# Embedding lookup with a small MLP on one core: columns of the next field a phase earlier, digits in three phases, the low part ahead of the picks

## The chip, the cores and the metric

One core of a Trainium2 chip. The time is device microseconds of one execution; of several timed executions the median is taken.

## The reference

```python
dense_out = jnp.maximum(dense_x @ w1 + b1, 0.0) @ w2 + b2            # (2048, 64)
emb = jax.vmap(lambda t, idx: t[idx], in_axes=(0, 1), out_axes=1)(tables, sparse_x)
interaction = jnp.concatenate([emb.reshape(2048, 26 * 64), dense_out], axis=1)
logits = jnp.maximum(interaction @ tw1 + tb1, 0.0) @ tw2 + tb2
return sigmoid(logits)                                               # (2048, 1)
```

There are 2048 rows, 13 dense inputs, 26 sparse fields with tables of 12,500 rows by 64 float32, 16 hidden units at the top.

## The kernel before, in words

The 26 fields are computed in two ways. Sixteen are **gathered**: GpSimd issues 256 indirect DMAs (L418, 128 rows each), VectorE transposes the rows in 32 chunks (`turn_chunk`, L710), TensorE multiplies each chunk with its part of tw1 and adds it into `hidden_ps` (`add_chunk`, L886). The last four chunks are held back and added into another bank (`add_held`, L874). VectorE joins the two at the end (L787), before it sums both sides (L792).

Ten fields are **looked up** without a gather. The whole table of such a field is loaded (SyncE, two fields ahead), VectorE transposes it (`turn_table`, L656), TensorE projects it to 16 units per row (`project`, L833, for a table's end L827). The projected table then stands in the role of weights, and a 0/1 matrix of columns, made from the indices, selects rows of it by matmul (`look_up`, L852). A table has 12 whole groups of 1024 rows and an end (L864). Since the columns are a step function (a sigmoid with a steep slope, ScalarE, `make_onehot`, L446), the weights are differences of neighbouring groups. These are formed by VectorE: `take` transposes them out of PSUM (L662), `difference` subtracts (L670). They are then split in a high and a low part for the float32r matmuls: ScalarE rounds the high part (`high`, L467), VectorE subtracts it for the low part (`low`, L683), so each group costs two matmuls per bank of 512 columns, in four banks. After a field's last group VectorE `pick`s from each bank (L694, four of them): it compares a digit `h` of the index with the partition and keeps the matching part of the looked-up sums.

**Phases.** A field has seven phases, six of two whole groups each and one for the end; ten fields make 70 phases, m = 7 s + i. In phase m TensorE projects for phase m + 2, adds a waiting chunk, and does the look-ups of phase m (two groups, four banks, two parts: 16 matmuls of 128x512). VectorE in its loop turns the table of phase m + 3, takes out and subtracts phase m + 2, does the extra work of that phase (digits, keys, sums, chunks) and then the low part of m + 2. Its picks of field s stood between take and difference in the field's last phase (i = 6). ScalarE in phase m made one matrix of columns for phase m + 1, then the high part of m + 2, then the other matrix; in phase 5 (where phase 6 has no whole groups) it made no columns, and the first two of the next field came in phase 6, one ahead of the high part and one behind it. There are three buffers of columns, so matrix w waits for the look-up of w - 3 (`bank_done`). The bank of the next field's first look-up waits for its pick (`picked_ready`).

Every engine runs its list in order. Who goes first is written out by hand in the loops. Only the chunks are placed by a planner at build time (L88 to L103), which steps through the phases with estimated durations (`FIRST_PHASE, PHASE, LAST_PHASE, ADD`) and puts a chunk in a phase when its gather should have landed (`ISSUED, GATHER, LANDS`).

**Digits.** From the indices VectorE makes four digits per field and row: KEY, NONE, HH and E1. For the first field the key digit is made at once (`lookup_digits(0, 1)`) and spread by TensorE (L809); for the other fields all of them came in phase 0 (`lookup_digits(1, 10)` L569 to L585, `whole_h` L589 to L591, `other_digits` L595 to L603), with one transpose of all four (L603, `digitsT`). ScalarE stores them to HBM in phase 1 (L493), and SyncE and ScalarE load them back broadcast to all partitions: the key digit as `row_bc` (L320), E1 as `e_bc` (L347), HH as `h_bc` (L320). From `row_bc` come the keys of a field (`make_key`, L621, phases 4 and 5 of the field before), from `e_bc` the columns of the table's end (`make_last_columns`, L639). The row indices of the gathers other than the first 16 came in phase 1 (`index_rows`, L554 to L556).

At the start TensorE does 54 matmuls of ones (`run_up`, L803) while the first loads are under way.

Of the kernel before, what the change touches and what calls it, by code (L numbers as in the profile page):

```python
# [5 lines left out]
def embedding_mlp_kernel(nc, dense_x, sparse_x, tables, w1, b1, w2, b2, tw1, tb1, tw2, tb2, out):  # L6
# [27 lines left out]
    P = 128  # L34
# [6 lines left out]
    DMA = 16  # L41
# [46 lines left out]
    DENSE_PHASE = 2  # L88
    SIDE_CLOSED = PHASES - 2
    FIRST_PHASE, PHASE, LAST_PHASE, ADD, ISSUED, GATHER, LANDS = 13.5, 4.9, 1.9, 0.45, 4.3, 1.272, 4.3  # L90
# [40 lines left out]
    with ctx:  # L131
        def sb(name, shape, dt=f32):
            return ctx.enter_context(nc.sbuf_tensor(name, shape, dt))
# [60 lines left out]
        digitsT = sb("digitsT", [P, LOOKED_UP * 2 * SUB], f16)  # L194
# [26 lines left out]
        result = picked_sum[0:QS, 3 * BANK:4 * BANK]  # L221

# [35 lines left out]
        digits_stored = sem("digits_stored")  # L258
# [31 lines left out]
        picked_added = sem("picked_added")  # L290
        held_summed = sem("held_summed")
# [8 lines left out]
        RUN_UP = 54  # L300
        STORE_PHASE = 1
        ROWS_PHASE = 2
        SUM_PHASES = (0, 1)
        LAST_COLUMNS_PHASE = 3
        KEY_PHASES = (4, 5)
# [19 lines left out]
        def _(sp):  # L325
# [40 lines left out]
            sp.wait_ge(digits_stored, DMA)  # L366
# [57 lines left out]
        def _(act):  # L424
# [57 lines left out]
            for m in range(PHASES):  # L482
                s, i = divmod(m + 1, FIELD_PHASES)
                made = [s * WHOLE + PAIR * i + k for k in range(PAIR)] if m + 1 < PHASES and i < PAIRED else []
                if made:
                    make_onehot(made[0])
                if m + LEAD < PHASES:
                    high(m + LEAD)
                for w in made[1:]:
                    make_onehot(w)  # L490
                if m == STORE_PHASE:
                    act.wait_ge(digits_turned, 1)
                    act.dma_start(digits_dram.rearrange("s k (p j) -> p (s k) j", p=P),  # L493
                                  digitsT[:, :].rearrange("p (k j) -> p k j", j=SUB)).then_inc(digits_stored, DMA)
                if m == ROWS_PHASE:
                    act.wait_ge(digits_stored, DMA)
# [19 lines left out]

            act.wait_ge(head_weights, fill(HEAD_WEIGHTS))
# [6 lines left out]
        def _(dve):  # L524
# [68 lines left out]
            def other_digits():  # L593

                dve.tensor_scalar(beyond[:, :, :], local[:, :, :], float(WHOLE * GROUP_ROWS), None, ALU.is_ge)  # L595
                dve.tensor_scalar(e_i, local[:, :, :], SUB - 1, None, ALU.bitwise_and)
                link(dve.tensor_scalar(h_end, local[:, :, :], 5, H - 1, ALU.logical_shift_right, ALU.bitwise_and))
                link(dve.tensor_tensor(h_apart[:, :, :], h_end, h_whole[:, :, :], ALU.subtract))
                link(dve.tensor_tensor(h_moved[:, :, :], h_apart[:, :, :], beyond[:, :, :], ALU.mult))
                dve.tensor_tensor(digits[:, :, HH, :], h_moved[:, :, :], h_whole[:, :, :], ALU.add)  # L600
                link(dve.scalar_tensor_tensor(digits[:, :, E1, :], e_i, 1.0, beyond[:, :, :], ALU.add, ALU.mult))
                dve.wait_ge(digits_zeroed, 1)
                dve.transpose(digitsT[:, :], digits[:, :, :, :].rearrange("p s k t -> p (s k t)")).then_inc(digits_turned, 1)  # L603
# [129 lines left out]
            turn_table(1)  # L733
            take(1)
# [4 lines left out]
            for m in range(PHASES):  # L739
# [5 lines left out]
                if i == PAIRED and s < LOOKED_UP - 1:  # L745
                    for n in range(BANKS):
                        pick(s, n)
                if m + LEAD < PHASES:
                    difference(m + LEAD)
                if m == 0:  # L750
                    lookup_digits(1, LOOKED_UP)
                    whole_h()
                    other_digits()
                if m == 1:
                    index_rows(slice(1, TILES), TILES - 1,
                               sparse_sb[:, :].rearrange("p (t f) -> p t f", f=F)[:, 1:TILES, 0:GATHERED])
                    other_constants()
# [14 lines left out]
                if s + 1 < LOOKED_UP and i in KEY_PHASES:  # L772
                    for q in range(2 * (i - KEY_PHASES[0]), 2 * (i - KEY_PHASES[0]) + 2):
                        make_key(s + 1, q)
# [4 lines left out]
            for n in range(BANKS):  # L779
                pick(LOOKED_UP - 1, n)  # L780
# [6 lines left out]
            dve.tensor_tensor(second_side[:, last_cols], held_ps[0:UNITS, 0:P], second_side[:, last_cols], ALU.add)               .then_inc(held_summed, 1)  # L787
            dve.wait_ge(picked_added, BANKS)
            for cols in END_COLS:
                if cols.stop == BANK:  # L790
                    dve.wait_ge(held_summed, 1)
                dve.tensor_tensor(both_sides[:, cols], hidden_ps[0:UNITS, cols], second_side[:, cols], ALU.add)                   .then_inc(sides_summed, 1)  # L792

        @block.tensor
        def _(pe):
# [3 lines left out]
            def run_up():  # L799

                pe.wait_ge(ones16_ready, 1)
                for _ in range(RUN_UP):
                    pe.matmul(looked_ps[BANKS - 1][:, 0:P], ones16[:, :], ones16[:, :], start=True, stop=True)  # L803
# [64 lines left out]
            def add_held(n):  # L868

                tg, pair = CHUNKS[n]  # L870
                pe.wait_ge(embT_ready, n + 1)
                for k, f in enumerate(PAIRS[pair]):
                    for d in range(DBLKS):
                        last = pe.matmul(held_ps[0:UNITS, 0:P], w_bd[:, f * DBLKS + d, :], embT[:, n % TURNED, d, k, :],  # L874
                                         start=n == HELD[0] and k == 0 and d == 0,
                                         stop=n == HELD[-1] and k == len(PAIRS[pair]) - 1 and d == DBLKS - 1)
                last.then_inc(chunk_added, 1)
# [114 lines left out]
```

## Time and profile before

| | us |
|---|---|
| median of 3 timed runs | 389.87 (387.9 to 391.39) |
| the profiled execution's own time | 388.03 |
| span of its instructions, first to last | 386.0 |
| outside the span | 2.03 |
| mean granted TensorE clock | 0.967 of full speed |

All rows below are of this one profiled execution. Times in them are microseconds from the start of the span; in a row of a timeline the first number is when an instruction (or a merged run of `xN` like ones) began, the second how long it lasted, and the bracket at the end how long its engine had been idle and what ended that.

### The profile page before, as it was taken

The page shows a single profiled execution, that of the slowest core. Times are in us where ns is not written, and L with a number is a line of the kernel's source. Part 1 is how long each engine was busy: PE and PEld are TensorE (multiplying, and loading weights), DVE is VectorE, ACT ScalarE, POOL GpSimd, SP SyncE. Part 2 cuts the span into 40 slices and gives each one's busy share as a digit, 9 for nine tenths or more (in the row PEclk, how much of TensorE's full clock was granted, in tenths as well). Part 3 has the DMA queues.
Part 4 walks back from the last instruction along what each step waited for, and adds up shares of the span by engine and source line. Part 5 has one row for each costly group of instructions (what it writes and reads, how often), then busy time and mean ns, then how long its engine had stood idle before and what let it go on. Part 6 is the DMA issues. An engine that isn't in the chain of part 4 may idle for free.

```text
span 386.0 us, 5388 instructions
## 1 busy us (share of the span) xinstructions
PE 353.5 (92%) x1904; PEld 239.9 (62%) x1904; DVE 252.2 (65%) x492; ACT 264.8 (69%) x215; POOL 253.4 (66%) x270
## 2 busy tenths in 40 slices
PE   7686997997999799989979997999899799979996
PEld 6354755674777477557747774775577467746762
DVE  8389556567855865785678558557856776476631
ACT  3565848974984797398739847883977397659811
POOL 7743777777777777777777777777777777720000
PEclk9698999999999999989999998999899989999999
DMA  8994979429735943892397359537923973320000
GB/s 208 168 355 76 232 125 345 81 26 277 243 25 113 310 123 27 202 317 27 33 291 222 28 98 320 130 25 192 325 32 26 281 239 47 34 15 0 2 0 1
DMA packets 67239, 54.26 MB, mean 141 GB/s; under 512 B 19978, under 2 KB 63114, under 8 KB 67214
## 3 DMA queue, kind: packets, MB, share of 16 engines
q1 hardware_dynamic: 54860, 44.81, 36.6%
q0 software_dynamic: 8192, 8.40, 20.5%
q10 hardware_dynamic: 4162, 0.72, 0.9%
q8 instruction: 15, 0.25, 0.3%
q14 instruction: 10, 0.08, 0.1%
HBM read 53.74 MB, written 0.17 MB: 140 GB/s over the span
## 4 chain that ended last, share of the span: by engine, by line
PE 77%; DVE 9%; ACT 6%; SPq 3%; issue 2%; DMA 2%; ACTq 0%; DVEq 0%
PE looked_ps L852 55%; PE projected_ps L833 13%; DVE picked L694 5%; ACT onehot L446 4%; PE hidden_ps L886 3%; DMA table_end<-in_L_rec_tables 2%; SPq L315 2%; PE projected_ps L827 1%; ACT parts L467 1%; PE projected_ps L874 1%; SPq L362 1%; DVE diff L670 1%; PE hidden_ps L924 1%; DVE own L662 1%; PE looked_ps L864 1%
## 5 line engine op out<-in xcount | busy, mean ns | idle before, releaser
L418 POOL DMA_INDIRECT emb<-in_L_rec_tables,row_index x256 | 250.1, 977 | 87.5 <-issue 77.4
L852 PE MATMUL looked_ps<-onehot,parts 128*128 128x512 f32 x960 | 249.5, 410 | 22.0 <-ACT onehot L446 18.0
L446 ACT ACTIVATE onehot<-key,bias 128x2048 fp32r<-128x2048 int16 (+1 forms) x123 | 235.7, 1955 | 21.4 <-PE looked_ps L852 19.8
L852 PEld LDWEIGHTS looked_ps<-onehot,parts 128*128 128x128 f32 x960 | 177.2, 192 | 87.0 <-ACT onehot L446 25.1
L467 ACT ACTIVATE parts<-diff 128x256 fp32r<-128x256 f32 x60 | 24.6, 410 | 77.3 <-DVE diff L670 75.2
L656 DVE STREAM_TRANSPOSE tableT<-table 128x1024 f32<-128x1024 f32 x60 | 74.2, 1236 | 1.0 <-DMA table_end<-in_L_rec_tables 0.7
L833 PE MATMUL projected_ps<-tableT,w_bd 128*64 128x256 f32 x480 | 68.7, 409 | 5.3 <-DVE tableT L656 5.3
L662 DVE STREAM_TRANSPOSE own<-projected_ps 128x256 f32<-128x256 f32 x60 | 26.3, 438 | 68.2 <-PE projected_ps L833 68.0
L833 PEld LDWEIGHTS projected_ps<-tableT,w_bd 128*64 128x64 f32 x480 | 30.5, 142 | 38.0 <-issue 23.6
L683 DVE TENSOR_TENSOR parts<-diff,parts 128x256 fp32r<-128x256 f32 x60 | 24.9, 415 | 19.9 <-ACT parts L467 19.9
L694 DVE SCALAR_TENSOR_TENSOR picked<-h_bc,part_f,looked_ps 128x512 f32<-128x512 f16 x36 | 24.5, 743 | 7.4 <-PE looked_ps L864 7.2
L670 DVE TENSOR_TENSOR diff<-own 128x256 f32<-128x256 f32 x60 | 25.7, 428 | 1.8
L710 DVE STREAM_TRANSPOSE embT<-emb 128x512 f32<-128x512 f32 x32 | 22.0, 697 | 1.7 <-PE hidden_ps L886 1.7
L700 DVE TENSOR_TENSOR picked_sum<-picked_sum,picked 128x512 f32<-128x512 f32 x32 | 20.6, 683 | 0.0
L678 DVE TENSOR_TENSOR parts<-projected_ps,parts 32x128 fp32r<-32x128 f32 x20 | 5.6, 282 | 21.9 <-ACT parts L463 21.8
L886 PE MATMUL hidden_ps<-embT,w_bd 128*64 128x128 f32 x224 | 17.1, 276 | 0.0
L886 PEld LDWEIGHTS hidden_ps<-embT,w_bd 128*64 128x64 f32 x224 | 13.3, 137 | 3.6 <-issue 0.4
L621 DVE TENSOR_SCALAR key<-row_bc,part_key 128x512 int16<-128x512 int16 x40 | 14.2, 391 | 1.8 <-ACT row_bc L441 1.7
L508 ACT ACTIVATE picked_sum<-picked_sum 64x256 f32<-64x256 f32 x2 | 0.7, 408 | 11.5 <-DVE picked_sum L792 11.5
L639 DVE TENSOR_SCALAR last_columns<-e_bc,part_j 128x1024 fp32r<-128x1024 f16 x10 | 7.5, 746 | 0.0
L864 PE MATMUL looked_ps<-last_columns,parts 64*128 64x512 f32 x40 | 7.3, 445 | 0.0
L827 PEld LDWEIGHTS projected_ps<-w_bd,tableT 128*32 128x32 f32 x80 | 4.8, 109 | 3.8 <-issue 3.5
(104 smaller groups left out, 80.8 us busy)
## 6 DMA issues: line engine op xcount, KB each, us to landing
table<-in_L_rec_tables SPq DMA_DIRECT2D x9, 3072.0 KB
h_bc<-digits_dram SPq DMA_DIRECT2D x10, 512.0 KB, 6.9
emb<-in_L_rec_tables,row_index POOLq DMA_INDIRECT x256, 3.7
row_bc<-digits_dram SPq DMA_DIRECT2D x8, 512.0 KB, 5.1
e_bc<-digits_dram SPq DMA_DIRECT2D x20, 128.0 KB, 4.9
table<-in_L_rec_tables SPq DMA_DIRECT2D x1, 1536.0 KB
table<-in_L_rec_tables SPq DMA_DIRECT2D x1, 1024.0 KB, 7.7
table<-in_L_rec_tables SPq DMA_DIRECT2D x1, 512.0 KB, 3.9
```

The lines of the kernel that those rows point to most:

```text
L418: pool.indirect_dma_start(out=emb[:, tg % BUFFERS, f, t4 * D:(t4 + 1) * D], out_offset=None, in_=rows_v, in_offset=bass.IndirectOffsetOnAx ...
L446: act.activation(onehot[:, (s * WHOLE + g) % SLOTS, cols], key[:, s % 2, cols], ACT.Sigmoid, bias=bias[:, g:g + 1], scale=-STEEP).then_inc ...
L467: act.activation(parts[:, m % PART_SLOTS, 0, :], diff[:, pairs(m) % 2, :], ACT.Copy).then_inc(high_ready, 1)
L656: dve.transpose(turned, rows).then_inc(tableT_ready, 1)
L662: dve.transpose(own[:, 1 + PAIR * i:1 + PAIR * (i + 1), :].rearrange("p g (r h) -> p (g r) h", r=RUN), projected_ps[m % 2][:, 0:PAIR * P]. ...
L670: dve.tensor_tensor(diff[:, pairs(m) % 2, :].rearrange("p (g n) -> p g n", g=PAIR), own[:, 1 + PAIR * i:1 + PAIR * (i + 1), :], own[:, PAI ...
L683: dve.tensor_tensor(parts[:, m % PART_SLOTS, 1, :], diff[:, pairs(m) % 2, :], parts[:, m % PART_SLOTS, 0, :], ALU.subtract)\
L694: dve.scalar_tensor_tensor((picked if s else picked_sum)[:, cols], h_bc[:, s % 2, q, :], part_f[:, 1:2], looked_ps[q][:, :], ALU.is_equal, ...
L710: dve.transpose(embT[:, n % TURNED, :, 0:len(fields), :].rearrange("p d e (t j) -> p d (e t) j", j=SUB), rows.rearrange("p e (t d i) -> p ...
L833: last = pe.matmul(projected_ps[m % 2][b * UNITS:(b + 1) * UNITS, 0:PAIR * P], w_bd[:, (GATHERED + s) * DBLKS + d, :], turned[:, d, b, :, ...
L852: last = pe.matmul(looked_ps[q][:, :], parts[:, m % PART_SLOTS, part, k * P:(k + 1) * P], onehot[:, (s * WHOLE + g) % SLOTS, q * BANK:(q + ...
L886: last = pe.matmul(hidden(k, slice(tg * P, (tg + 1) * P)), w_bd[:, f * DBLKS + d, :], embT[:, n % TURNED, d, k, :], start=False, stop=False)
```

## The change

1. Columns of phase m + 1 are made in phase m as before where both have whole groups; the first two of the next field are made in phase 5 instead of 6 (one ahead of phase 5's high part, one behind it). For that the keys of a field move to phases 3 and 4 (for field 1 they stay at 4 and 5), the end's columns to phase 2 (field 0: still 5).
2. In a field's last phase VectorE does difference and low part first and the four picks at the phase's end.
3. The digits are spread out: `index_rows` and `lookup_digits(1, 10)` stand before phase 0 (ahead of `take(1)`), phase 0 keeps `whole_h` and transposes KEY and NONE alone, phase 1 has the first part of the other digits, phase 2 their end and the transpose of HH and E1. Two stores instead of one, in phases 0 and 2; the load of field 1's rows in phase 1. `other_constants` moves to phase 3, the dense part one phase later.
4. At the start ScalarE takes the four keys' rows two by two, and makes the first high part after the second bank's columns instead of after the first's. The run-up is 15 matmuls of 512 columns instead of 54 of 128.
5. The held chunks put the two fields of a pair in two halves of the bank's partitions, so at the end one more copy (ScalarE) and one more add (VectorE) join the halves.
6. The planner's constants change; with the new ones its loop puts every chunk in the same phase as with the old, with the same four held.

```diff
-    DENSE_PHASE = 2
+    DENSE_PHASE = 3
-    FIRST_PHASE, PHASE, LAST_PHASE, ADD, ISSUED, GATHER, LANDS = 13.5, 4.9, 1.9, 0.45, 4.3, 1.272, 4.3
+    FIRST_PHASE, PHASE, LAST_PHASE, ADD, ISSUED, GATHER, LANDS = 13.0, 4.95, 1.8, 0.43, 5.0, 1.276, 4.5
...
-        RUN_UP = 54
-        STORE_PHASE = 1
-        ROWS_PHASE = 2
+        RUN_UP = 15
+        STORE_PHASES = (0, 2)
+        ROWS_PHASE = 1
         SUM_PHASES = (0, 1)
-        LAST_COLUMNS_PHASE = 3
-        KEY_PHASES = (4, 5)
+        LAST_COLUMNS_PHASE = 2
+        KEY_PHASES = (3, 4)
+        FIRST_KEY_PHASES = (4, 5)
...
             for n, q in enumerate(ORDER):
-                if n == 0:
-                    take_key(0)
-                    take_key(1)
-                elif n < BANKS - 1:
-                    take_key(n + 1)
+                if n < 2:
+                    take_key(2 * n)
+                    take_key(2 * n + 1)
                 act.wait_ge(key_ready, n + 1)
                 columns_of(0, slice(q * BANK, (q + 1) * BANK), first_columns if n < BANKS - 1 else onehot_ready)
-                if n == 0:
+                if n == 1:
                     high(0)
...
             for m in range(PHASES):
-                s, i = divmod(m + 1, FIELD_PHASES)
-                made = [s * WHOLE + PAIR * i + k for k in range(PAIR)] if m + 1 < PHASES and i < PAIRED else []
+                s, i = divmod(m, FIELD_PHASES)
+                first = s * WHOLE + PAIR * (i + 1)
+                made = [first + k for k in range(PAIR)] if i < PAIRED and first < LOOKED_UP * WHOLE else []
                 if made:
                     make_onehot(made[0])
                 if m + LEAD < PHASES:
                     high(m + LEAD)
                 for w in made[1:]:
                     make_onehot(w)
...
+            act.wait_ge(chunk_added, len(CHUNKS))
+            act.activation(held_second[:, :], held_ps[UNITS:SIDES * UNITS, 0:P], ACT.Copy).then_inc(held_taken, 1)
             act.wait_ge(head_weights, fill(HEAD_WEIGHTS))
...
             low(0)
             turn_table(1)
+            index_rows(slice(1, TILES), TILES - 1,
+                       sparse_sb[:, :].rearrange("p (t f) -> p t f", f=F)[:, 1:TILES, 0:GATHERED])
+            lookup_digits(1, LOOKED_UP)
             take(1)
...
-                if i == PAIRED and s < LOOKED_UP - 1:
-                    for n in range(BANKS):
-                        pick(s, n)
                 if m + LEAD < PHASES:
                     difference(m + LEAD)
                 if m == 0:
-                    lookup_digits(1, LOOKED_UP)
+                    turn_digits(0)
                     whole_h()
+                if m == 1:
                     other_digits()
-                if m == 1:
-                    index_rows(slice(1, TILES), TILES - 1,
-                               sparse_sb[:, :].rearrange("p (t f) -> p t f", f=F)[:, 1:TILES, 0:GATHERED])
+                if m == 2:
+                    end_digits()
+                    turn_digits(1)
+                if m == 3:
                     other_constants()
...
                 if m + LEAD < PHASES:
                     low(m + LEAD)
-            for n in range(BANKS):
-                pick(LOOKED_UP - 1, n)
+                if i == PAIRED:
+                    for n in range(BANKS):
+                        pick(s, n)
...
-                for k, f in enumerate(PAIRS[pair]):
-                    for d in range(DBLKS):
-                        last = pe.matmul(held_ps[0:UNITS, 0:P], w_bd[:, f * DBLKS + d, :], embT[:, n % TURNED, d, k, :],
-                                         start=n == HELD[0] and k == 0 and d == 0,
+                for d in range(DBLKS):
+                    for k, f in enumerate(PAIRS[pair]):
+                        last = pe.matmul(held_ps[k * UNITS:(k + 1) * UNITS, 0:P], w_bd[:, f * DBLKS + d, :], embT[:, n % TURNED, d, k, :],
+                                         start=n == HELD[0] and d == 0, stop=n == HELD[-1] and d == DBLKS - 1)
```

## Rows read from the trace of the kernel before

**Rows 1.** The page: granted TensorE clock in tenths, 40 slices of 9.65 us.

```profile
PEclk9698999999999999989999998999899989999999
```

**Rows 2.** What PE waited for: us in total, times, longest us.

```profile
PE looked_ps L852 <- ACT onehot L446: 18.0, 9, 2.0
PE projected_ps L833 <- DVE tableT L656: 5.3, 3, 3.3
```

**Rows 3.** Timeline around the end of field 1, VectorE and ScalarE.

```profile
85.72 2.01 ACT L446 ACTIVATE onehot<-key,bias 128x2048 fp32r<-128x2048 int16 x1
...
89.14 0.45 DVE L662 STREAM_TRANSPOSE own<-projected_ps 128x256 f32<-128x256 f32 x1 [1.87 <-PE projected_ps L833]
89.63 2.72 DVE L694 SCALAR_TENSOR_TENSOR picked<-h_bc,part_f,looked_ps 128x512 f32<-128x512 f16 x4
...
92.27 0.42 DVE L670 TENSOR_TENSOR diff<-own 128x256 f32<-128x256 f32 x1
...
92.78 0.42 ACT L467 ACTIVATE parts<-diff 128x256 fp32r<-128x256 f32 x1 [5.05 <-DVE diff L670]
93.11 3.89 ACT L446 ACTIVATE onehot<-key,bias 128x2048 fp32r<-128x2048 int16 x2
93.23 0.42 DVE L683 TENSOR_TENSOR parts<-diff,parts 128x256 fp32r<-128x256 f32 x1 [0.54 <-ACT parts L467]
```

**Rows 4.** Timeline of VectorE around the end of field 2, where a chunk is added.

```profile
124.13 0.45 DVE L662 STREAM_TRANSPOSE own<-projected_ps 128x256 f32<-128x256 f32 x1 [1.77 <-PE projected_ps L833]
125.08 2.72 DVE L694 SCALAR_TENSOR_TENSOR picked<-h_bc,part_f,looked_ps 128x512 f32<-128x512 f16 x4 [0.50 <-PE looked_ps L864]
```

**Rows 5.** The chain that ended last, in order of time: start us, us, what.

```profile
95.15 2.11 PE looked_ps L852 x8
97.26 1.01 PE projected_ps L833 x8
...
165.19 2.85 PE looked_ps L852 x8
168.03 1.86 PE projected_ps L833 x8
...
308.59 2.90 PE looked_ps L852 x8
311.49 1.82 PE projected_ps L833 x8
```

**Rows 6.** Stretch behind field 3's end: busy us, then granted clock, DMA share, GB/s.

```profile
167.00:169.00 2.00, 2.00 (x9) 0.97 (x9) 1.62 (x2) 2.00 (x3) 1.39 (x3) 0.50 1.09 381
```

**Rows 7.** Timeline from the second take to phase 2's look-ups.

```profile
19.09 0.45 DVE L662 STREAM_TRANSPOSE own<-projected_ps 128x256 f32<-128x256 f32 x1 [4.63 <-PE projected_ps L833]
...
22.20 1.25 DVE L656 STREAM_TRANSPOSE tableT<-table 128x1024 f32<-128x1024 f32 x1 [0.74 <-DMA table_end<-in_L_rec_tables]
...
23.81 0.42 DVE L670 TENSOR_TENSOR diff<-own 128x256 f32<-128x256 f32 x1
...
29.68 0.85 DVE L603 STREAM_TRANSPOSE digitsT<-digits 128x640 f16<-128x640 f16 x1
30.45 0.38 DVE L683 TENSOR_TENSOR parts<-diff,parts 128x256 fp32r<-128x256 f32 x1
...
32.04 1.08 PE L833 MATMUL projected_ps<-tableT,w_bd 128*64 128x256 f32 x8 [3.29 <-DVE tableT L656]
...
33.05 5.52 PE L852 MATMUL looked_ps<-onehot,parts 128*128 128x512 f32 x16
```

**Rows 8.** DMA issues: count, KB each, median us from issue to landing.

```profile
h_bc<-digits_dram SPq DMA_DIRECT2D x10, 512.0 KB, 6.9
```

**Rows 9.** The same chain: a chunk in mid-kernel, a held one, the last adds.

```profile
103.18 0.44 PE hidden_ps L886 x8
...
377.07 0.87 PE projected_ps L874 x8
...
379.68 1.73 PE hidden_ps L924 x4
```

More of the change, by code:

```diff
@@ L193, in embedding_mlp_kernel @@
         digits = sb("digits", [P, LOOKED_UP, DIGITS, TILES], f16)
-        digitsT = sb("digitsT", [P, LOOKED_UP * 2 * SUB], f16)
+        digitsT = sb("digitsT", [P, 2, LOOKED_UP * SUB], f16)
         e_bc = sb("e_bc", [P, BANKS_HALF * BANK], f16)
@@ L221, in embedding_mlp_kernel @@
         result = picked_sum[0:QS, 3 * BANK:4 * BANK]
+        held_second = both_sides[:, LAST_TG * P:BANK]
         hidden_ps = pb("hidden_ps")
@@ L257, in embedding_mlp_kernel @@
         digits_turned = sem("digits_turned")
-        digits_stored = sem("digits_stored")
+        digits_stored = [sem(f"digits_stored{k}") for k in range(2)]
         rows_loaded = sem("rows_loaded")
@@ L290, in embedding_mlp_kernel @@
         picked_added = sem("picked_added")
+        held_taken = sem("held_taken")
         held_summed = sem("held_summed")
@@ L365, in _ @@
             load_table(1)
-            sp.wait_ge(digits_stored, DMA)
+            for stored_digits in digits_stored:
+                sp.wait_ge(stored_digits, DMA)
             load_ends(0)
@@ L490, in _ @@
                     make_onehot(w)
[L491 to L494, printed above, removed]
+                if m in STORE_PHASES:
+                    k = STORE_PHASES.index(m)
+                    act.wait_ge(digits_turned, k + 1)
+                    act.dma_start(digits_dram.rearrange("s k (p j) -> p s k j", p=P)[:, :, k, :],
+                                  digitsT[:, k, :].rearrange("p (s j) -> p s j", j=SUB)).then_inc(digits_stored[k], DMA)
                 if m == ROWS_PHASE:
-                    act.wait_ge(digits_stored, DMA)
+                    act.wait_ge(digits_stored[0], DMA)
                     load_digits(act, 1, 0, row_bc[:, :, :].bitcast(f16), rows_loaded)
@@ L599, in other_digits, with end_digits, turn_digits @@
                 link(dve.tensor_tensor(h_moved[:, :, :], h_apart[:, :, :], beyond[:, :, :], ALU.mult))
-                dve.tensor_tensor(digits[:, :, HH, :], h_moved[:, :, :], h_whole[:, :, :], ALU.add)
+            def end_digits():
+                link(dve.tensor_tensor(digits[:, :, HH, :], h_moved[:, :, :], h_whole[:, :, :], ALU.add))
                 link(dve.scalar_tensor_tensor(digits[:, :, E1, :], e_i, 1.0, beyond[:, :, :], ALU.add, ALU.mult))
+            def turn_digits(k):
                 dve.wait_ge(digits_zeroed, 1)
-                dve.transpose(digitsT[:, :], digits[:, :, :, :].rearrange("p s k t -> p (s k t)")).then_inc(digits_turned, 1)
+                dve.transpose(digitsT[:, k, :].rearrange("p (s j) -> p s j", j=SUB),
+                              digits[:, :, 2 * k:2 * (k + 1), :].rearrange("p s k t -> p s (k t)")).then_inc(digits_turned, 1)
             def other_constants():
@@ L771, in _ @@
                         sum_picked(s - 1, n)
-                if s + 1 < LOOKED_UP and i in KEY_PHASES:
-                    for q in range(2 * (i - KEY_PHASES[0]), 2 * (i - KEY_PHASES[0]) + 2):
+                key_phases = KEY_PHASES if s else FIRST_KEY_PHASES
+                if s + 1 < LOOKED_UP and i in key_phases:
+                    for q in range(2 * (i - key_phases[0]), 2 * (i - key_phases[0]) + 2):
                         make_key(s + 1, q)
@@ L787, in _ @@
             dve.tensor_tensor(second_side[:, last_cols], held_ps[0:UNITS, 0:P], second_side[:, last_cols], ALU.add)               .then_inc(held_summed, 1)
+            dve.wait_ge(held_taken, 1)
+            dve.wait_ge(held_summed, 1)
+            dve.tensor_tensor(second_side[:, last_cols], held_second[:, :], second_side[:, last_cols], ALU.add)\
+               .then_inc(held_summed, 1)
             dve.wait_ge(picked_added, BANKS)
@@ L790, in _ @@
                 if cols.stop == BANK:
-                    dve.wait_ge(held_summed, 1)
+                    dve.wait_ge(held_summed, 2)
                 dve.tensor_tensor(both_sides[:, cols], hidden_ps[0:UNITS, cols], second_side[:, cols], ALU.add)                   .then_inc(sides_summed, 1)
@@ L802, in run_up @@
                 for _ in range(RUN_UP):
-                    pe.matmul(looked_ps[BANKS - 1][:, 0:P], ones16[:, :], ones16[:, :], start=True, stop=True)
+                    pe.matmul(looked_ps[BANKS - 1][:, :], ones16[:, :],
+                              ones16[:, :].rearrange("p (o n) -> p o n", o=1).to_broadcast([P, BANK // P, P]),
+                              start=True, stop=True)
             def spread_keys(n):
@@ L871, in add_held @@
                 pe.wait_ge(embT_ready, n + 1)
-                for k, f in enumerate(PAIRS[pair]):
-                    for d in range(DBLKS):
-                        last = pe.matmul(held_ps[0:UNITS, 0:P], w_bd[:, f * DBLKS + d, :], embT[:, n % TURNED, d, k, :],
-                                         start=n == HELD[0] and k == 0 and d == 0,
-                                         stop=n == HELD[-1] and k == len(PAIRS[pair]) - 1 and d == DBLKS - 1)
+                for d in range(DBLKS):
+                    for k, f in enumerate(PAIRS[pair]):
+                        last = pe.matmul(held_ps[k * UNITS:(k + 1) * UNITS, 0:P], w_bd[:, f * DBLKS + d, :], embT[:, n % TURNED, d, k, :],
+                                         start=n == HELD[0] and d == 0, stop=n == HELD[-1] and d == DBLKS - 1)
                 last.then_inc(chunk_added, 1)
```

## The prediction

> **What bounds the kernel now.** I read the chain that ended last first: it runs from the first look-ups to the end mostly along TensorE, with a break at each field's end. So the question is when TensorE stands still. The waits of PE [rows 2] give two sums: 18.0 us in 9 waits, none longer than 2.0, for ScalarE's columns, one at each field's end; and 5.3 us for turned tables, 3.29 of it at once [rows 7]. The page's clock line [rows 1] shows a third loss: the clock is granted in full except in a few slices (a 6 near the start, then five 8s, of which the last four lie behind field ends). At full clock the second look-up of a field and the projection behind it take 2.11 + 1.01 = 3.12 us; behind four of the nine field ends they take 2.85 + 1.86 = 4.71 in the first case and 2.90 + 1.82 = 4.72 in the last [rows 5], with half the clock granted, its level of 1.2 GHz [rows 6]. So a fall costs 1.6 us, and each followed 2.0 us of standing still. In the remaining time TensorE runs from one phase to the next, and other engines have slack there.
>
> The timeline of a field's end [rows 3] shows why PE waits. VectorE takes out the next group's projection (89.14), then does four picks, 89.63 to 92.35, and only then the difference (92.27). ScalarE, with one matrix of columns done at 87.73, sits idle for 5.05 us until that difference, rounds the high part at 92.78, and only then makes the second matrix, ready at about 95.0. PE's first look-up had ended 2.0 earlier, at 93.15; the second begins at 95.15 [rows 2, 5].
>
> All sums are against the profiled execution's own 388.03 (span 386.0 and 2.03 around it). It lies 1.84 under the median of the runs shown, about one clock fall; if falls differ from run to run, a kernel without them should have its median at its profiled time.
>
> **The field ends.** After the change the second matrix stands right behind phase 5's high part. It waits for a buffer that phase 5's first look-up frees, some 2.1 us into that phase's 3.9 of look-ups, so at about 86.1; it ends near 88.1. Take ends at 89.59 as before. Then difference (89.63); ScalarE's high part 0.51 later, as between 92.27 and 92.78; the low part 0.45 after that, as between 92.78 and 93.23; it takes 0.42. So the picks start about 1.3 later than before. PE's first look-up needs each bank's pick and ends 1.3 later, at 94.45; the second follows at once, its columns being ready. Gain: 2.0 - 1.3 = 0.7. VectorE's total work is the same, so what it turns after the picks is as early as before, and that is early enough: the next projection has its table at 94.8 and is wanted at 96.5.
>
> Where a chunk is added in phase 5, PE reaches the field's last look-ups 0.5 later, and the picks waited for PE: they began at 125.08, not at the take's end, 124.58 [rows 4]. There the new order begins them at 124.61 + 1.3 = 125.93, so 0.85 later, and the gain is 1.15. Four field ends (2, 4, 5, 7) are of this kind, four (1, 3, 6, 8) of the other: 4 x 1.15 + 4 x 0.7 = 7.4. The first field's end is its own case: its keys are made in phase 5 itself, so phase 5's high part stands behind a matrix that waits for them, and VectorE runs about 2 late there; against that the dense product moves from phase 5 into the wait. I take 0.5 (bounds: loses 0.5, gains 1.6). Sum: 7.9.
>
> **The clock.** PE now stands still 1.2 us at most before the first bank (0.8 with a chunk), then in pieces of a quarter microsecond between banks: a pick takes 2.72 / 4 = 0.68 [rows 3], the two matmuls of a bank 0.43. No fall in this trace followed so little. I take all four as gone: 4 x 1.6 = 6.3. Bounds: none goes (0), all go (6.3), or new ones come (a rival). Here a rule of the Trainium skill speaks against the change: "TensorE: Matmul & The Clock Gate", section "A second HAM failure mode: psum-queue depth-cycling", tells of a kernel that cycles through PSUM banks, where small idle times between groups of matmuls were enough for the clock to swing. The banks here are paced in just that way; by the rule the falls stay or spread (the rival below), by the rows they go.
>
> **The start.** The bound there is a load: table 3 is turned at 22.20, when its DMA lands [rows 7], and nothing in the change hastens that load. What comes before, PE's earlier first look-up, the two-by-two keys, 15 wide matmuls in place of 54, can only help or hurt ahead of that point. The 15 have no row; a look-up's eight matmuls of the same 512 columns take 2.11 at full clock [rows 5], so 15 take 4.0, or 7.9 at half, at worst some 2.5 more than the old ones. VectorE's 4.63 us of idleness before the second take [rows 7] hides that, and also receives the moved index and key work. That is 13 small instructions; from 24.23 (the difference's end) to 29.68 some twenty such took 5.45, so 0.27 each, 3.5 to 4 us in all. It fits, barely; if not, it eats into the next term.
>
> After the difference of phase 0 VectorE now does only `whole_h`, three instructions, 0.8, and half a transpose (between 0.43 and the whole 0.85; I take 0.45, it being half the elements), where it spent 6.2 before. Low part at 25.5 instead of 30.45, table 4 ready (1.25) at 27.1. Then something else is last: PE's look-ups of phase 1, which wait for columns and ended at 32.04 - 3.29 = 28.75. The projection goes from 32.04 to 28.75: 3.3. The phase behind it took 5.52 [rows 7] instead of the 3.9 of other phases, the same 1.6 of a fall. But PE now does its early work sooner and so stands still, with one projection in between, for some 3 us before 23.5, about as long as the 3.29 that led to that fall. I assume the fall comes again, now ahead of phase 1. Gain 3.3; bounds 0 (VectorE's moved work late, or ScalarE held by the wait for the first store) and 4.9 (no fall). The second store comes at about 33, as the single one did, and `h` of field 0 lands 6.9 us after its issue [rows 8], before the picks near 50. With the index work earlier the gathers end some 9 us sooner, but chunks have waited for none, so this is worth nothing. Phases 1 to 3 get the rest of the digits and constants, 2 us together, beside PE's 4.9 per phase.
>
> **The end.** A held chunk costs 0.87 on PE, a mid-kernel one, on two halves of the array's columns at once, 0.44 [rows 9]. All four are on the chain: 4 x 0.43 = 1.7. The extra copy and add are, by the nearest rows (0.42 for ScalarE's and 0.42 for VectorE's 128x256, [rows 3]), 0.9 together with no overlap, and lie beside the last two adds of picks, 1.73 [rows 9]; uncovered they would leave 0.8 of this term.
>
> **Sum.** 7.9 + 6.3 + 3.3 + 1.7 = 19.2; 388.03 - 19.2 = **368.8 us**, also for the median by what was said above.
>
> **Rivals.**
> *The falls stay.* For it: each pick still paces a bank, and a fall needed only 2.0 us of idleness. Against it: five of nine field ends had that idleness without a fall. With four falls 368.8 + 6.3 = 375.1; with one at all nine field ends 368.8 + 9 x 1.6 = 383.2. The skill's rule named above would give one of these.
> *The start gives nothing.* ScalarE waits in phase 1 for the first store, issued while the second table's load is in flight; or the moved digits make phase 0 late. For it: that wait holds all of ScalarE's list. Against it: two matrices are queued ahead, nearly 4 us. 368.8 + 3.3 = 372.1.
> *Slower: the low part holds up the picks.* The picks now stand behind a low part that waits for ScalarE's high part, which stands behind matrix 13, which waits for a buffer. If ScalarE is two matrices late (3.9 us) there, matrix 13 ends at 92.0 instead of 88.1, the high part comes 1.9 after the difference is ready, and the picks start 3.2 later instead of 1.3. Each field end then loses 1.2 instead of gaining: 9 x 1.2 = 10.8. PE stands still over 3 us each time, so nine falls instead of four: 8.0. 388.0 + 10.8 + 8.0 - 3.3 - 1.7 = 401.8. The point where it turns from gain to loss at a field end is 2.0 us of delay in the picks. Against it: ScalarE idled 5.05 us there, more than the matrix put into the gap takes (2.01).
> *The change doesn't free the columns.* If matrix 13 still came only after the high part, it would be ready at 90.6 + 2.0 = 92.6, before the delayed look-up's end (94.45): the same time. So this would not show in the sum.
>
> **How the numbers follow.** Forecast 0.66; four falls stay 0.14; falls everywhere 0.04; the start gives nothing 0.08; half of the field ends' gain missing for a reason I don't see (372.8) 0.05; slower 0.03. The range reaches from 364.5 (start at 4.9, first field end at 1.6, 1.5 for falls that the median had beyond the profile's) to 376.0 (four falls, and the end's cover gone). About 1%, 3.9 us, is what a measurement of this kernel can tell from no change: all cases but the last lie over 1% below, the falls everywhere only just. So faster 0.95, same 0.02 (falls everywhere and another loss), slower 0.03.
>
> **What would show it.** PE's 9 waits for ScalarE's columns gone, in their place waits for picks, 1.2 and 0.25 long; the difference right behind the take at each field's end, four picks behind the low part; no 8 in the clock line behind field ends; projection of phase 4 near 29 to 30 and no digits work between difference and low part in phase 0; held chunks of 0.44. Wrong would be: ScalarE still idle over 3 us before a second matrix, VectorE's low part waiting over 1 us at field ends, a fall at most field ends, or PE waiting for a table later than phase 1.

## The result, and the profile after

| | before | after |
|---|---|---|
| median of 4 timed runs, us | 389.0 (387.9 to 391.39) | 369.01 (366.67 to 370.36) |
| ratio, 95% interval | | 0.947 (0.940 to 0.954) |
| the profiled execution, us | 388.03 | 366.67 |
| its span | 386.0 | 364.8 |
| mean granted clock | 0.967 | 0.985 |

Faster by 5.3%, and the median is 0.2 us from the forecast. The profiled execution gained 21.4 us where the working gave 19.2, and it lies 2.3 under the median, so part of that closeness is luck; below is which term was off by how much.

The page after, the clock in 40 slices of 9.12 us. The 8s behind field ends are gone; the seventh slice (54.7 to 63.8, the first field's end) has a new one.

```profile
PEclk9889998999999999999999999999999999999999
```

What PE waited for after, the answer to [rows 2] (L874 is the look-up, L855 the projection, L706 the picks). ScalarE's columns are no longer in the list; eight waits for picks, at most 1.1 each, stand in their place, and one for the ReLU of the dense part (L505).

```profile
PE looked_ps L874 <- DVE picked L706: 6.7, 8, 1.1
...
PE hidden_ps L928 <- ACT picked L505: 1.6, 1, 1.6
```

Timeline after: the start, the first field's end, field 1's end (the answer to [rows 3]), field 2's ([rows 4]), and the last field's last look-ups.

```profile
21.44 1.25 DVE L668 STREAM_TRANSPOSE tableT<-table 128x1024 f32<-128x1024 f32 x1 [2.20 <-DMA table_end<-in_L_rec_tables]
...
22.74 1.87 PE L855 MATMUL projected_ps<-tableT,w_bd 128*64 128x256 f32 x8 [2.67 <-DVE tableT L668]
...
29.25 1.08 PE L855 MATMUL projected_ps<-tableT,w_bd 128*64 128x256 f32 x8
...
34.16 1.08 PE L855 MATMUL projected_ps<-tableT,w_bd 128*64 128x256 f32 x8
...
47.95 2.01 ACT L450 ACTIVATE onehot<-key,bias 128x2048 fp32r<-128x2048 int16 x1 [3.44 <-DVE key L633]
...
50.55 0.73 PE L886 MATMUL looked_ps<-last_columns,parts 64*128 64x512 f32 x4
...
52.06 0.66 ACT L505 ACTIVATE picked<-dense_ps,b_sb 32x512 f32<-32x512 f32 x1
...
52.86 0.61 PE L928 MATMUL hidden_ps<-picked,dense_w 32*64 32x512 f32 x1 [1.58 <-ACT picked L505]
...
53.61 2.72 DVE L706 SCALAR_TENSOR_TENSOR picked_sum<-h_bc,part_f,looked_ps 128x512 f32<-128x512 f16 x4
54.07 1.97 PE L855 MATMUL projected_ps<-tableT,w_bd 128*64 128x256 f32 x8
...
82.66 2.01 ACT L450 ACTIVATE onehot<-key,bias 128x2048 fp32r<-128x2048 int16 x1 [0.63 <-PE looked_ps L874]
...
85.39 0.73 PE L886 MATMUL looked_ps<-last_columns,parts 64*128 64x512 f32 x4
85.50 0.45 DVE L674 STREAM_TRANSPOSE own<-projected_ps 128x256 f32<-128x256 f32 x1 [1.87 <-PE projected_ps L855]
...
85.99 0.42 DVE L682 TENSOR_TENSOR diff<-own 128x256 f32<-128x256 f32 x1
...
86.51 0.42 ACT L471 ACTIVATE parts<-diff 128x256 fp32r<-128x256 f32 x1 [1.84 <-DVE diff L682]
...
86.96 0.42 DVE L695 TENSOR_TENSOR parts<-diff,parts 128x256 fp32r<-128x256 f32 x1 [0.54 <-ACT parts L471]
87.30 2.72 DVE L706 SCALAR_TENSOR_TENSOR picked<-h_bc,part_f,looked_ps 128x512 f32<-128x512 f16 x4
88.19 4.44 PE L874 MATMUL looked_ps<-onehot,parts 128*128 128x512 f32 x16 [1.05 <-DVE picked L706]
...
92.56 1.08 PE L855 MATMUL projected_ps<-tableT,w_bd 128*64 128x256 f32 x8
...
119.82 0.73 PE L886 MATMUL looked_ps<-last_columns,parts 64*128 64x512 f32 x4
...
121.30 2.72 DVE L706 SCALAR_TENSOR_TENSOR picked<-h_bc,part_f,looked_ps 128x512 f32<-128x512 f16 x4
...
354.08 0.73 PE L886 MATMUL looked_ps<-last_columns,parts 64*128 64x512 f32 x4
```

At field 1's end each step comes in the foretold order and distance: difference at once after the take, high part 0.52 later, low part 0.45 after that, picks 1.80 behind the take's beginning (before: 0.49). Both look-ups now run as one row of 16 matmuls. At field 2's end the picks begin 1.48 behind the last look-ups (119.82) where it was 0.63 before (124.45 and 125.08), the 0.85 foretold.

Marks of the kernel before, from its timeline: the projection of phase 5 and the last look-ups of fields 1 and 9 split the span so that the gain can be told by stretch; the projection behind field 1's end (97.19) and field 2's last look-ups are used in readings.

```profile
38.71 1.08 PE L833 MATMUL projected_ps<-tableT,w_bd 128*64 128x256 f32 x8
...
89.02 0.74 PE L864 MATMUL looked_ps<-last_columns,parts 64*128 64x512 f32 x4
...
97.19 1.08 PE L833 MATMUL projected_ps<-tableT,w_bd 128*64 128x256 f32 x8
...
124.45 0.73 PE L864 MATMUL looked_ps<-last_columns,parts 64*128 64x512 f32 x4
...
373.59 0.73 PE L864 MATMUL looked_ps<-last_columns,parts 64*128 64x512 f32 x4
```

| stretch | before | after | gain | forecast |
|---|---|---|---|---|
| to table 3's turning (its load) | 22.20 | 21.44 | 0.76 | 0 |
| from there to the projection of phase 5 | 16.51 | 12.72 | 3.79 | 3.3 |
| to field 1's last look-ups (holds field 0's end) | 50.31 | 51.23 | -0.92 | 0.5 |
| to field 9's last look-ups (eight field ends) | 284.57 | 268.69 | 15.88 | 7.4 + 6.3 |
| to the end of the span | 12.41 | 10.72 | 1.69 | 1.7 |

The fourth stretch, fields 2 to 9, comes out alike within 0.13 us wherever the code of these fields is alike, so it is the measure for the experiments below; medians carry the noise of the start. The second stretch is much less sharp: the six kernels below with the changed start as it stands (after, e1, e6, e7, e9, e10) took 12.57 to 13.96 for it, the four with the old start (before, e2, e3, e4) 15.32 to 16.60.

### The profile page after: what moved, and what is told of

It reads as the page before. It is cut to its first block, busy times and chain, and to the rows that moved or that the text cites. A ratio compares the mean times of both kernels' runs of the same rounds, so it can differ in the third digit from the quotient of the medians.

```text
span 364.8 us, 5317 instructions
## 1 busy us (share of the span) xinstructions
PE 345.2 (95%) x1865; PEld 232.3 (64%) x1865; DVE 250.1 (69%) x494; ACT 265.0 (73%) x216; POOL 256.1 (70%) x270
## 4 chain that ended last, share of the span: by engine, by line
PE 85%; DVE 5%; SPq 3%; DMA 2%; issue 2%; ACT 2%; ACTq 0%; DVEq 0%
PE looked_ps L874 63%; PE projected_ps L855 14%; PE hidden_ps L907 3%; DMA table_end<-in_L_rec_tables 2%; DVE picked L706 2%; SPq L318 2%; PE projected_ps L849 2%; DVE own L674 1%; DVE diff L682 1%; ACT parts L471 1%; PE hidden_ps L945 1%; SPq L365 1%; PE projected_ps L896 1%; ACT onehot L450 1%; PE hidden_ps L938 0%
## 5 line engine op out<-in xcount | busy, mean ns | idle before, releaser
L422 POOL DMA_INDIRECT emb<-in_L_rec_tables,row_index x256 | 252.8, 988 | 78.9 <-issue 77.4
L874 PE MATMUL looked_ps<-onehot,parts 128*128 128x512 f32 x960 | 243.1, 404 | 9.0 <-DVE picked L706 6.7
L874 PEld LDWEIGHTS looked_ps<-onehot,parts 128*128 128x128 f32 x960 | 175.1, 189 | 70.9 <-issue 24.2
L855 PE MATMUL projected_ps<-tableT,w_bd 128*64 128x256 f32 x480 | 67.4, 403 | 4.0 <-DVE tableT L668 4.0
L855 PEld LDWEIGHTS projected_ps<-tableT,w_bd 128*64 128x64 f32 x480 | 29.9, 139 | 36.1 <-issue 23.9
L706 DVE SCALAR_TENSOR_TENSOR picked<-h_bc,part_f,looked_ps 128x512 f32<-128x512 f16 x36 | 24.4, 741 | 5.2 <-PE looked_ps L886 5.2
L633 DVE TENSOR_SCALAR key<-row_bc,part_key 128x512 int16<-128x512 int16 x40 | 13.1, 366 | 0.2
L886 PE MATMUL looked_ps<-last_columns,parts 64*128 64x512 f32 x40 | 7.3, 444 | 0.0
L823 PE MATMUL looked_ps<-ones 128*128 128x512 f16 x15 | 5.7, 568 | 1.1 <-DVE ones L539 1.1
```

Source lines behind the costliest of these rows:

```text
L422: pool.indirect_dma_start(out=emb[:, tg % BUFFERS, f, t4 * D:(t4 + 1) * D], out_offset=None, in_=rows_v, in_offset=bass.IndirectOffsetOnAx ...
L706: dve.scalar_tensor_tensor((picked if s else picked_sum)[:, cols], h_bc[:, s % 2, q, :], part_f[:, 1:2], looked_ps[q][:, :], ALU.is_equal, ...
L855: last = pe.matmul(projected_ps[m % 2][b * UNITS:(b + 1) * UNITS, 0:PAIR * P], w_bd[:, (GATHERED + s) * DBLKS + d, :], turned[:, d, b, :, ...
L874: last = pe.matmul(looked_ps[q][:, :], parts[:, m % PART_SLOTS, part, k * P:(k + 1) * P], onehot[:, (s * WHOLE + g) % SLOTS, q * BANK:(q + ...
```

## The experiments

| kernel | median | ratio to before, 95% | table 3 turned at | fields 2 to 9 |
|---|---|---|---|---|
| before | 389.0 | | 22.20 | 284.57 |
| after | 369.01 | 0.947 (0.940 to 0.954) | 21.44 | 268.69 |
| e1 after, picks first | 362.99 | 0.931 (0.927 to 0.935) | 22.44 | 262.82 |
| e2 before, low part first | 371.76 | 0.952 (0.947 to 0.956) | 24.66 | 268.74 |
| e3 before, columns early | 364.32 | 0.933 (0.930 to 0.937) | 23.43 | 262.75 |
| e4 before, wait filled | 381.63 | 0.977 (0.973 to 0.982) | 23.18 | 278.43 |
| e5 after, digits late | 369.46 | 0.947 (0.941 to 0.953) | 22.72 | 268.71 |
| e6 after, held on one half | 371.25 | 0.952 (0.945 to 0.959) | 23.39 | 268.62 |
| e7 e1, first field's end mended | 360.49 | 0.924 (0.918 to 0.929) | 25.68 | 262.87 |
| e8 e7, start filled | 358.75 | 0.919 (0.914 to 0.925) | 25.68 | 262.76 |
| e9 e7, both columns first | 360.25 | 0.926 (0.920 to 0.933) | 22.33 | 264.97 |
| e10 after, ReLU first | 367.06 | 0.942 (0.935 to 0.949) | 23.81 | 268.69 |

**The two halves of the change at a field's end (e1, e2, e3).** In e1 the picks go back to their old place:

```diff
                     take(m + LEAD)
+                if i == PAIRED and s < LOOKED_UP - 1:
+                    for n in range(BANKS):
+                        pick(s, n)
                 if m + LEAD < PHASES:
                     difference(m + LEAD)
...
-                if i == PAIRED:
-                    for n in range(BANKS):
-                        pick(s, n)
```

> The changed kernel, but with the four picks back between take and difference; the next field's columns stay a phase early. Theory: the columns alone take the wait away, and the low part ahead of the picks only delays the picks, by 1.3 us at four field ends and 0.85 at four. Then PE's second look-up follows the first at once and 4 x 1.3 + 4 x 0.85 = 8.6 us more are gained: about 360.5. Rival: the late difference makes ScalarE late with the third and fourth matrix, and PE waits for those in the field's second phase instead: gain of 0 to 3, 366 to 369.

e2 is the kernel before with only that move in the other direction; e3 is the kernel before with only the early columns (`first = s * WHOLE + PAIR * (i + 1)`, keys and the end's columns a phase earlier).

> The kernel before, with one part of the change: in a field's last phase difference and low part come first and the picks last; the columns are made when they were. Theory: the second matrix comes right behind the earlier high part, 2 us before the delayed look-up ends, so the field ends gain what the whole change gains there, 1.0 at five and 1.4 at four, 10.5 in all, and the clock falls go (about 6): about 372.5. Rival: without early columns the second look-up still waits, the picks are later on top, no gain or a loss: 389 or more.

> The kernel before, with the other part: columns of the next field made in phase 5, keys in phases 3 and 4, the end's columns in phase 2; the picks stay ahead of the difference. Theory: 2.3 us at each of eight field ends (the 2.0 of waiting and 0.3 of filling the array anew), about 1 at the first, and the clock falls go (6): 389 - 18.4 - 1 - 6 = about 363.6. Rival: ScalarE is late afterwards and PE waits in the field's second phase: 372 to 380.

e2 has the fields of the whole change (268.74 against 268.69), e3 those of e1 (262.75, 262.82). Either half alone takes the wait for columns away. Together they are worth no more than the weaker one: with the low part first, early columns add nothing to fields 2 to 9, and with early columns the low part first costs 5.9 us. e3 alone beats the whole change. The waits of PE in e2:

```profile
PE looked_ps L850 <- DVE picked L694: 6.7, 8, 1.1
```

They are the same eight waits for picks as after the change. In e1 there are none; its field 1's end in the timeline, and the chain that ended last just behind it:

```profile
87.04 0.73 PE L888 MATMUL looked_ps<-last_columns,parts 64*128 64x512 f32 x4
...
87.65 2.72 DVE L706 SCALAR_TENSOR_TENSOR picked<-h_bc,part_f,looked_ps 128x512 f32<-128x512 f16 x4
...
92.91 1.08 PE L857 MATMUL projected_ps<-tableT,w_bd 128*64 128x256 f32 x8
```

```profile
93.19 0.49 DVE diff L682
...
93.77 0.42 ACT parts L471
94.19 1.91 ACT onehot L450
...
96.14 2.09 PE looked_ps L876 x8
```

From the last look-ups to the next phase's projection it is 5.87 us instead of 7.17 (85.39 to 92.56 after): the 1.3 expected. But the fields gained 5.9, not 8.6: the chain runs next over the late difference, its high part and the matrix behind it, which is the rival's mechanism at a small size. e9 makes that matrix ahead of the high part.

**Both columns ahead of the high part (e9)**, on e7:

```diff
+                ahead = made[1:] if i == 0 and s else []
+                for w in ahead:
+                    make_onehot(w)
                 if m + LEAD < PHASES:
                     high(m + LEAD)
```

> e7, and in the first phase of each field from the second on ScalarE makes both matrices of columns ahead of the high part. Theory: e1 gained 0.85 and 0.5 per field end instead of 1.3 and 0.85 because the chain of waits runs there over the late difference, the high part and the matrix behind it (the field's fourth); ahead of the high part that matrix is ready a microsecond earlier, and the 0.3 to 0.45 per field come back, 2.4 to 3.6 in all: about 357.5, fields of 33.2 (no chunk at the end) instead of 33.5. Rival: PE is bound by the picks and its own work there, fields as in e7: 360.5.

The three fields without a chunk in their phase 1 (4, 6 and 9) became 0.28 to 0.40 shorter than in e7, as the theory had it; the five with one became 0.59 to 0.66 longer. The later high part makes VectorE's low part late, the chunk's transpose behind it too, and PE waits for that instead, five times:

```profile
PE hidden_ps L912 <- DVE embT L725: 3.6, 5, 0.8
```

So the cause stands, the remedy doesn't pay: fields 2 to 9 are 2.1 longer in all, and the medians (360.25 and 360.49) don't differ.

**The clock (e4).** The kernel before, with matmuls of ones (nothing is computed with them) in PE's wait:

```diff
+                    if m and i == 0:
+                        fill_wait()
                     look_up(first_step(m) + 1)
```

> The kernel before, with seven matmuls of ones (512 columns, 1.5 us at full clock, into a free bank) in PE's wait between the first and the second look-up of each field from the second on. Nothing is computed with them. Theory that the falls follow from standing still: the four falls behind field ends go, 1.6 each, the waits stay: about 383 (no granted clock under 1.0 behind a field end). Rival: falls come whatever PE does there: 389; or the matmuls push the look-up: 389 to 392.

The page's clock line of e4, and its waits of PE:

```profile
PEclk9688999999999999999999999999999999999999
```

```profile
PE looked_ps L859 <- ACT onehot L447: 4.4, 9, 0.5
```

The wait for columns remains, as the rest of what the filling covers, but no fall follows it. Fields 2 to 9 gained 284.57 - 278.43 = 6.1: the four fields that begin with a fall before are 1.49 to 1.58 shorter, the other four alike within 0.02. It is not the luck of one execution: the four of e4 were granted a mean clock of 0.980 to 0.987, the seven of the kernel before that were timed beside them 0.954 to 0.964. So the falls followed from PE's standing still.

**The first field's end (e7, e10).** e10 moves one block of ScalarE's list ahead of the columns of its phase:

```diff
+                if m == DENSE_PHASE + 2:
+                    act.wait_ge(bottom_in_psum, 1)
+                    act.activation(bottomT[:, :], dense_ps[0:QS * H_BOT, :], ACT.Relu, bias=b1_sb[:, 0:1])\
+                       .then_inc(bottom_ready, 1)
                 if made:
                     make_onehot(made[0])
```

> The changed kernel, with ScalarE's ReLU of the dense part ahead of phase 5's columns; keys and picks as in the changed kernel. Theory: at the first field's end the dense product waited 1.6 for that ReLU and pushed the projection behind it past the picks; without it the projection ends before the picks release the banks (first pick done near 54.3 on the profile's clock, where the look-up began at 56.0), so 1.6 is gained, and 1.6 more if the clock then doesn't fall there: 366 to 367.5; from the first field's last look-ups to the second's 31.7 to 33.3 instead of 34.8. Rival: the late keys alone set it: 34 or more, 369.

Its first field's end in the timeline:

```profile
52.86 0.73 PE L886 MATMUL looked_ps<-last_columns,parts 64*128 64x512 f32 x4
...
53.53 0.64 PE L928 MATMUL hidden_ps<-picked,dense_w 32*64 32x512 f32 x1
...
55.86 2.72 DVE L706 SCALAR_TENSOR_TENSOR picked_sum<-h_bc,part_f,looked_ps 128x512 f32<-128x512 f16 x4
56.75 4.47 PE L874 MATMUL looked_ps<-onehot,parts 128*128 128x512 f32 x16 [1.13 <-DVE picked_sum L706]
```

The dense product follows at once, no fall comes, and from the first to the second last look-ups (52.86 to 86.18) it is 33.3 instead of 34.8, the upper end of what was expected: the picks still begin 3.0 behind the last look-ups, held by the late keys. e7 mends both, on e1 (`FIRST_KEY_PHASES = (3, 4)`):

> The kernel with picks first (e1), and at the first field's end two more edits: ScalarE's ReLU of the dense part ahead of phase 5's columns instead of behind them, and field 1's keys in phases 3 and 4 like those of the other fields. Theory: at the first field's end PE waits 1.6 for that ReLU, and the picks come 2 late because phase 5's high part stands behind a matrix that waits for keys; both go, and the clock fall there too: from the first field's last look-ups to the second's 34.8 becomes about 32, so 2.5 to 3 faster than e1, about 360.3. Rival: field 1's rows are not loaded by phase 3, VectorE waits for them and PE for its low part: no gain, 363 or more.

There the same stretch is 31.6, where e1 has 34.8, and the median is 2.5 under e1's, as expected. VectorE picks right behind the last look-ups (0.61, in e10 3.0):

```profile
25.68 1.25 DVE L668 STREAM_TRANSPOSE tableT<-table 128x1024 f32<-128x1024 f32 x1 [6.31 <-DMA table_end<-in_L_rec_tables]
...
54.94 0.73 PE L888 MATMUL looked_ps<-last_columns,parts 64*128 64x512 f32 x4
...
55.55 2.72 DVE L706 SCALAR_TENSOR_TENSOR picked_sum<-h_bc,part_f,looked_ps 128x512 f32<-128x512 f16 x4
```

**The start (e5, e8).** e5 moves `index_rows` and `lookup_digits(1, 10)` back into phase 0.

> The changed kernel, with the index work and the key digits of fields 1 to 9 back in phase 0, ahead of the first transpose of digits. Theory: VectorE's low part of phase 2 and table 4 come 4.1 us later (the index work's 1.3 and the key digits' 2.8), table 4 at about 30.3 where the look-ups of phase 1 end at 29.3, and ScalarE's columns for the second half of phase 2 half a microsecond late on top: 1.0 to 1.5 slower, 370 to 370.5, more if the longer standing still brings a second clock fall there. Rival: hidden by the load of the table, no difference: 369. Rival: all of it on the path, 373.

Timeline of e5: table 3 turned, the projections of phases 4 and 5.

```profile
22.72 1.25 DVE L668 STREAM_TRANSPOSE tableT<-table 128x1024 f32<-128x1024 f32 x1 [3.86 <-DMA table_end<-in_L_rec_tables]
...
31.61 1.08 PE L855 MATMUL projected_ps<-tableT,w_bd 128*64 128x256 f32 x8
...
36.85 0.44 PE L855 MATMUL projected_ps<-tableT,w_bd 128*64 128x256 f32 x2
```

From table 3 to the projection of phase 5 it takes 14.13 instead of 12.72, 1.4 more, the expected size. But that isn't shown to be the digits' doing: e6, with the start of the changed kernel, took 13.96, and phase 1's look-ups, in part at half clock, took 4.53 to 5.95 in the six kernels with that start (5.69 here). The medians (0.45 apart, intervals overlapping) don't resolve it either. What the digits' move is worth stays open.

> e7 with ten matmuls of ones (2.2 us at full clock, into a free bank, nothing computed with them) behind the projection that precedes PE's wait for table 3. Theory: that wait, 2.7 to 3.7 long, makes the clock fall ahead of phase 1 (its projection took 1.9 instead of 1.0, its look-ups 4.7 to 5.4 instead of 3.9); filled, they run at full clock, and 1.2 to 1.6 are gained: about 359. Rival: the columns of phase 1 are last anyway: under 0.5.

```diff
                     if m == 0:
                         project(LEAD)
+                        fill_wait()
```

The windows of e8 at the start, with the granted clock ahead of DMA share and GB/s:

```profile
20.00:22.00 2.00, 2.00 (x10) 0.75 (x7) 0.00 (x0) 0.31 (x1) 1.63 (x2) 0.66 0.96 242
22.00:24.00 2.00, 2.00 (x6) 0.49 (x4) 0.00 (x0) 0.00 (x0) 1.45 (x2) 0.50 1.08 330
...
28.00:30.00 2.00, 2.00 (x8) 1.28 (x5) 1.93 (x6) 2.00 (x3) 1.39 (x3) 0.50 1.09 383
```

In its profile the table came late (25.68). The filling itself (ten matmuls from 20.19 on) took 4.02 us, most of it at half clock, behind a wait of 2.04 us, and ended 2.8 us before the projection that it was to lead up to; the clock fell again there and stayed low in the look-ups. So the trace doesn't show what was to be shown. The median is 1.7 under e7's, with overlapping intervals. This one is inconclusive; e8 has the lowest median of all, but isn't shown to beat e7.

**The end (e6).** The held chunks on one half of the bank, as before, without the copy and the second add.

> The changed kernel, with the held chunks added on one half of the bank as before, without the extra copy and add. Theory: four held chunks cost 0.87 instead of 0.43 to 0.5 on PE at the end, all of it on the path: 1.7 slower, 370.7; in the trace the time from the last field's end columns to the last add of picks grows from 5.1 to 6.8. Rival: the copy and the add at the end eat it: no difference.

The chain of e6 and, below, that of the changed kernel:

```profile
357.92 1.89 PE projected_ps L890 x16
...
360.67 0.88 PE projected_ps L890 x8
```

```profile
354.81 1.02 PE projected_ps L896 x16
...
356.69 0.44 PE projected_ps L896 x6
```

From the last field's L880 or L886 to the end of the adds it is 7.74 (357.26 to 365.00) against 6.00 (354.15 to 360.15): 1.74, as expected. (The 0.44 is six of a chunk's eight matmuls; another 0.11 of the chunk stands ahead of it in the chain.) The medians of e6 and the changed kernel have overlapping intervals, but the time from the last field's last look-ups to the end of the span is sharp: 12.38 to 12.44 in the five kernels with the chunks on one half, 10.62 to 10.72 in the seven with both.

## Why the prediction came out as it did

**Field ends.** The order of events was as foretold, the size was not. Against e4, the old order without falls, fields 2 to 9 gained 278.43 - 268.69 = 9.7 where 7.4 was forecast: 1.0 at each of the ends 1, 3, 6, 8 (0.7) and 1.4 at 2, 4, 5, 7 (1.15). The delay of the picks was right (1.3 and 0.85); the wait that goes was put too low. From the first pick to the next projection field 1's end took 7.56 before (89.63 to 97.19) and takes 5.26 now (87.30 to 92.56), so its going is worth 2.3 and not 2.0. Of the 0.3, 0.17 is that eight matmuls behind a wait take 2.11 [rows 5] and half a row of sixteen 3.89 / 2 = 1.94; the rest isn't traced.

**The first field's end** is the step that failed, with its sign: 0.5 gain forecast, 0.9 loss measured. "The dense product moves from phase 5 into the wait" overlooked that ScalarE's ReLU for it stands in the same list behind the matrix that moved to phase 5. PE waited 1.58 for it, and the clock fell there (the projection took 1.97 instead of 1.08). In the same stretch e10, with the ReLU ahead, takes 49.70 instead of 51.23, a gain of 0.6 on the kernel before; e3, which leaves the dense part in its old phase, takes 48.32, a gain of 2.0.

**The clock.** All four falls went, as taken: 6.1 by e4, where the sum had 6.3 (four times 1.6 is 6.4). e4 shows the cause by a filling that changes nothing else. What the rule weighed ahead of the result tells of (the Trainium skill, "TensorE: Matmul & The Clock Gate", section "A second HAM failure mode: psum-queue depth-cycling") did not come about here: at eight field ends the banks were paced by the picks (2.72 / 4 = 0.68 each) behind waits of up to 1.1, and the full clock was granted throughout.

**The start** was 3.8 instead of 3.3, with the fall that was assumed (projection 1.87 instead of 1.08). The look-ups of phase 1 were last, as forecast: the projection of phase 4 began at 29.25, where 29 to 30 was named. The 3.8 is of two single executions; by the means of the four kernels with the old start (16.2) and the six with the new (13.0) it is 3.2. Which of the start's edits brings it was not separated.

**The end** gave 1.69 for 1.7. The copy and add lay beside the last adds of picks.

**The median.** That it would equal the profiled time was wrong by 2.3. The changed kernel's profile had the earliest table of all twelve, and its other runs granted less clock (0.977 to 0.981 against 0.985). A median forecast from one profiled execution carries both uncertainties, and that they and the errors of the terms nearly cancelled was luck.

**The rival that changed nothing** ("the change doesn't free the columns ... the same time") held the most: e2 shows that the early columns add nothing in this change, and e1 and e3 what I had not drawn from it, that the low part ahead of the picks then is pure cost. Its price, 1.3 and 0.85, stood in the working.

## What to carry to other kernels

When a wait is attacked from two sides at once, try each side alone: here either was enough, and the costlier one hid the other's worth (5.9 us). A step moved into a gap is free only if everything it waits for stands ahead of the gap in its own engine's list. Here PE, having stood still for 2.0 us, lost 1.5 to 1.6 more to the clock behind four of nine field ends, so there the wait cost nearly double, and filling it paid although the wait itself stayed (e4: 7.8 us in the median, the ratio 0.977).

## What I had not expected of the hardware

The load of the first table, issued from nearly the same list of instructions in every kernel, let VectorE turn table 3 at 21.44 in the earliest profile and at 25.68 in the latest of twelve. All that follows moves with it, and this spread of 4.2 us is larger than two of the four terms of the sum (3.3 and 1.7); a stretch between two marks inside the kernel (fields 2 to 9) repeated within 0.13 us for kernels with like fields.
